# A recurrence's scan split by unit for three batches, and its last sums divided in two around clock products

## Chip, cores and metric

One Trainium2 chip. The program runs on 8 cores at once, each with its own share of the tokens. The metric is the device time of the slowest core, in microseconds.

## What is computed

The reference is one block of a language model: a mixture-of-experts feed-forward layer, an attention layer of the recurrent kind (WKV), and the same feed-forward layer again. The part that the change touches is the recurrence:

```python
def step(S, inp):
    r_t, k_t, v_t = inp
    kv = k_t[..., :, None] * v_t[..., None, :]
    o = jnp.einsum('bhi,bhij->bhj', r_t, S + u[None, :, :, None] * kv)
    S = w[None, :, :, None] * S + kv
    return (S, o)
...
o = _wkv_scan(r, k, v, w, time_first)
o = o.reshape(Bx, Tx, Cx)
y = o * g @ Wo.T
mu = jnp.mean(y, axis=-1, keepdims=True)
var = jnp.mean((y - mu) ** 2, axis=-1, keepdims=True)
return (y - mu) * jax.lax.rsqrt(var + EPS) * ln_w + ln_b
```

Inputs are 4 sequences of 256 tokens with 256 channels, 16 heads of 16 channels. Each head keeps a 16 by 16 state, which decays and takes in one outer product of key and value at every token.

## The kernel before, in words

Each core has 128 tokens of one sequence (its own) and the 128 before them (the prefix). The kernel is written out by hand: every engine has its own list of instructions, and semaphores alone tie the lists together. No planner reorders them. The stages are the first feed-forward layer (0 to 63 us in the profile), the attention layer (63 to 91) and the second feed-forward layer (91 to the end).

In the attention layer the channels lie on the partitions, in K = 2 blocks of 128 (k = 0, 1), and the tokens along a row. The state of a head is an i by j matrix; it is computed for one value channel j of all heads at a time. The 16 values of j are handled as BATCHES = 8 batches (b) of UB = 2 units (u). A unit is one j for both blocks, 2 x 128 = 256 columns; a batch is 512 columns. A batch goes through these steps:

- `spread_v` (PE): products with 0/1 matrices spread v's channel j over its head, into one of three PSUM banks (G0, G1, T0).
- `outer(b)` (DVE, L1050): keys times that bank, in place, counts up kv_done.
- `scan` (DVE, L1058): the recurrence along the tokens, by a scan instruction with the decays, from the bank into `state[b % 2]` in SBUF (in the arena `raw`), counts up scan_done. It waits until POOL has finished with the batch two before, whose state lies in the same place.
- the product with r (POOL, L483 for a whole batch, L488 for one unit): state times r, into one of three buffers `rs(b)`, counts up rs_done. The very last unit is left to DVE: `last_times_r` (L1097), two products of 128 columns, count up rs_last.
- `sum_heads(g)` (PE, L1348): group g of four takes batches 2g and 2g + 1, and sums over the 16 channels of each head by products of 128 by 32 with 0/1 columns, into the banks Y0 (k = 0) and U0 (k = 1). These two add up over all groups.

`SPLIT_AT` = 6 is the first batch that DVE and POOL handle by unit instead of whole. `keep_clock` (L1281) issues products of the identity with itself into a spare bank (U1). They compute nothing that is used; WARM_SUMS = 3 of them stand after each of the batches 5, 6 and 7 in PE's list, 6 passes each, since an fp32 product takes two passes and leaves two records.

After the last sums DVE multiplies them by the gate (`gate_sums`, L1068), PE projects (L1460 and L1464), norms follow on DVE and ACT, twelve passes of `keep_clock` and the transposes L1174 on PE, and the second feed-forward layer begins.

DVE's list around the change: for b from 1 to SPLIT_AT - 1, `outer(b + 1)`, then `scan` of b whole; then `outer(7)`; then the scans of batches 6 and 7 by unit; then `last_times_r`; then `gate_sums`. PE's list: for each b, `spread_v(b + 2)`, `sum_heads(b // 2 - 1)` if b is even and not 0, `keep_clock` if b is 5 or more; after the loop the sums of the last group.

Of the kernel before, what the change touches and what calls it, by code (L numbers as in the profile page):

```python
# [85 lines left out]
UB = 2  # L86
BATCHES = D // UB
QUADS = 4
GROUPS_OF_SUMS = D // QUADS
assert QUADS * GROUPS_OF_SUMS == D and 2 * UB == QUADS  # L90
SPLIT_AT = BATCHES - 2


C_BIAS = 0
# [38 lines left out]
def macaron(nc, x_d, w_d, aw_d, c_d, decay_rows_d, times_d, out_d):  # L133
    ctx = ExitStack()
    with ctx:
# [6 lines left out]
        def sem(name):  # L142
            return ctx.enter_context(nc.semaphore(name))
# [130 lines left out]
        def rs(b):  # L274
            return products[b % RS]


        def value_of(b, u):

            return b // 2 + QUADS * (UB * (b % 2) + u)  # L280

        def sums_of(b):

            return b // 2 + 1

        def units_of_pool(b):

            return UB - (b == BATCHES - 1)

        def values_of(b):  # L290
            return VB[b % len(VB)][:, :]

        def all_units(part):

            return part.unsqueeze(1).broadcast_to([P, UB, K, P])

        def by_unit(part):
            return part.rearrange("p (u k) t -> p u k t", k=K)
# [4 lines left out]
        def by_k(part):  # L303
# [36 lines left out]
        vb_done, kv_done, scan_done, rs_done, sum_done = (  # L340
            sem(n) for n in ("vb_done", "kv_done", "scan_done", "rs_done", "sum_done"))
# [61 lines left out]
        def _(pool):  # L403
# [74 lines left out]
            for b in range(BATCHES):  # L478
                pool.wait_ge(scan_done, b + 1)
                if b >= RS:  # L480
                    pool.wait_ge(sum_done, sums_of(b - RS))
                if b < SPLIT_AT:
                    nc.gpsimd.tensor_tensor(by_unit(rs(b)), by_unit(state[:, b % 2]), all_units(r_t[:]),  # L483
                                            ALU.mult).then_inc(rs_done, 1)
                else:
                    for u in range(units_of_pool(b)):
                        pool.wait_ge(scan_done, SPLIT_AT + (b - SPLIT_AT) * UB + u + 1)
                        nc.gpsimd.tensor_tensor(by_unit(rs(b))[:, u], by_unit(state[:, b % 2])[:, u], r_t[:],  # L488
# [258 lines left out]
        def _(dve):  # L747
# [291 lines left out]
            for m in "kr":  # L1039
                first = P if m == "k" else 0  # L1040
# [5 lines left out]
            def outer(b):  # L1046

                dve.wait_ge(vb_done, b + 1)
                bank = values_of(b).rearrange("p (u k t) -> p u k t", u=UB, k=K)
                nc.vector.tensor_tensor(bank, all_units(ks[:, :, 0:P]), bank, ALU.mult).then_inc(kv_done, 1)  # L1050

            def scan(b, first, units):

                dve.wait_ge(kv_done, b + 1)
                if b >= 2:
                    dve.wait_ge(rs_done, b - 1)
                part, cols = slice(first * K, (first + units) * K), slice(first * K * P, (first + units) * K * P)
                nc.vector.tensor_tensor_scan(  # L1058
                    state[:, b % 2, part].rearrange("p u t -> p (u t)"),
                    decay_t[:, part].rearrange("p u t -> p (u t)"),  # L1060
                    values_of(b)[:, cols], 0.0, ALU.mult, ALU.add).then_inc(scan_done, 1)
# [29 lines left out]
            def last_times_r(u):  # L1091

                b = BATCHES - 1
                dve.wait_ge(scan_done, SPLIT_AT + UB + u + 1)
                dve.wait_ge(sum_done, sums_of(b - RS))
                for k in range(K):
                    nc.vector.tensor_tensor(by_unit(rs(b))[:, u, k], by_unit(state[:, b % 2])[:, u, k], r_t[:, k],  # L1097
                                            ALU.mult).then_inc(rs_last, 1)
# [7 lines left out]
            dve.wait_ge(k_out, 1)  # L1106
            outer(0)
            scan(0, 0, UB)
            outer(1)
            for b in range(1, SPLIT_AT):  # L1110
                outer(b + 1)
                scan(b, 0, UB)
                for work in between.get(b, ()):
                    work()
            outer(BATCHES - 1)
            for b in range(SPLIT_AT, BATCHES):
                for u in range(UB):
                    scan(b, u, 1)
            last_times_r(UB - 1)
            gate_sums()  # L1120

# [39 lines left out]
        def _(pe):  # L1161
# [116 lines left out]
            def keep_clock(bank, operand, products):  # L1278

                for _ in range(products):  # L1280
                    nc.tensor.matmul(bank[:, 0:P], operand, operand, start=True, stop=True)  # L1281

            def own_project(m, bank, done):

                first = P if m in "vk" else 0
                for c in range(K):
                    for kk in range(K):
                        mm = nc.tensor.matmul(by_k(half(bank, 0))[:, c, :],
                                              aw[:, MIX.index(m), kk, c * P:(c + 1) * P],
                                              xm[m][:, kk, first:first + P], start=(kk == 0), stop=(kk == K - 1))  # L1290
                mm.then_inc(done, 1)
# [17 lines left out]
            def prefix_project(m, bank, done):  # L1309

                for kk in range(K):
                    mm = nc.tensor.matmul(half(bank, 0), xm[m][:, kk, 0:P], aw[:, MIX.index(m), kk, :],
                                          start=(kk == 0), stop=(kk == K - 1))
                mm.then_inc(done, 1)

            def spread_v(b):

                if b >= len(VB):
                    pe.wait_ge(scan_done, b - len(VB) + 1)
                pe.wait_ge(v_hi_done, 1)  # L1320
                for u in range(UB):
                    nc.tensor.matmul(half(VB[b % len(VB)], u), spread(value_of(b, u)), v_hi[:, :, 0:P],
                                     start=(u == 0), stop=False)
                pe.wait_ge(v_lo_done, 1)
                for u in range(UB):
                    mm = nc.tensor.matmul(half(VB[b % len(VB)], u), spread(value_of(b, u)), v_lo[:, :, 0:P],
                                          start=False, stop=(u == UB - 1))
                mm.then_inc(vb_done, 1)

            def sum_heads(g):  # L1330

                if g == 0:
                    pe.wait_ge(kpre_out, 1)
                for b in (2 * g, 2 * g + 1):
                    for u in range(UB):
                        last = u >= units_of_pool(b)
                        if last:
                            pass
                        elif b < SPLIT_AT:
                            pe.wait_ge(rs_done, b + 1)  # L1340
                        else:
                            pe.wait_ge(rs_done, SPLIT_AT + (b - SPLIT_AT) * UB + u + 1)
                        at = (D - 1 - value_of(b, u) % QUADS) * HEADS
                        rows = slice(value_of(b, u) // QUADS * P // QUADS, (value_of(b, u) // QUADS + 1) * P // QUADS)
                        for k in range(K):
                            if last:
                                pe.wait_ge(rs_last, k + 1)
                            mm = nc.tensor.matmul(SUMS[k][rows], sum_z[:, at:at + P // QUADS], rs(b)[:, u * K + k, :],  # L1348
                                                  start=(g == 0), stop=(g == GROUPS_OF_SUMS - 1))
                            if last:  # L1350
                                mm.then_inc(sum_done, 1)
                if not last:
                    mm.then_inc(sum_done, 1)

            def other_sums():
# [21 lines left out]
            def own_sums():  # L1377

                pe.wait_ge(ruk_done, 1)
                pe.wait_ge(g_out, 1)  # L1380
                nc.tensor.matmul(half(Y[1], 0), head_ones, own, start=True,
                                 stop=True).then_inc(diag_mm, 1)
# [52 lines left out]
            for b in range(BATCHES):  # L1435
                if b + 2 < BATCHES:
                    spread_v(b + 2)
                if b == 2:
                    pe.wait_ge(xm_g_done, 1)
                    pe.wait_ge(ffn_added, 2)  # L1440
                    own_project("g", Y[1], g_mm)
                if b == 0:
                    pe.wait_ge(xm_pre_done, 2)
                    pe.wait_ge(k_out, 1)
                    prefix_project("v", U[1], vpre_mm)
                if b == 3:
                    own_sums()
                if b == 5:
                    other_sums()
                if b and b % 2 == 0:  # L1450
                    sum_heads(b // 2 - 1)
                if b >= 5:
                    keep_clock(U[1], ident, WARM_SUMS)
                if b == 2:
                    prefix_state()
            sum_heads(GROUPS_OF_SUMS - 1)
            pe.wait_ge(wo_mid, K)
            for kk in range(K):
                pe.wait_ge(og_done, kk + 1)
# [94 lines left out]
```

## Time and profile before

| | |
|---|---|
| median of 3 runs | 124.67 us (124.58 to 125.07) |
| the profiled execution | 125.08 us |
| its span, slowest core (core 5) | 123.3 us; the cores lie from 122.1 to 123.3 |
| PE busy | 115.6 us, 94% of the span |
| DVE busy | 85.8 us, 70% |
| ACT busy | 66.4 us, 54% |
| POOL busy | 44.7 us, 36% |
| last scans to the gate product, core 5 | 83.18 to 86.99 us from the span's start |

The profile describes one execution on its slowest core. The span runs from the first to the last instruction of that core; the measured time lies 1.8 us above it. The engines are PE (TensorE), DVE (VectorE), ACT (ScalarE), POOL (GpSimd) and SP (SyncE). Matmuls are pipelined, so records of PE overlap: the time from one start to the next says how fast they follow each other, and the length of a record says how long one takes from end to end. Records of DVE overlap a little too. In a row that merges several instructions, the first number is the start of the first, and the second reaches to the end of the last.

### The profile page before, as it was taken

To read this page: it belongs to the slowest core of one execution; us is meant where nothing else is said; L and a number is where in the kernel's file an instruction comes from. 1 tells how busy PE (TensorE), PEld (TensorE's weight loads), DVE (VectorE), ACT (ScalarE), POOL (GpSimd) and SP (SyncE) were. 2 spreads that over 40 slices of the span, in tenths; PEclk is the share of its full clock that TensorE was granted. 3 is DMA by queue.
4 is the path that set the end of the run, shared out by engine and by line. 5 is a ranking of instruction groups with operands and counts; after the bars stand their busy time and mean duration, and the time that the engine had idled before them with its cause. 6 is when DMAs were issued, how large, how long until landed. Compare 5 with 4: busy or idle time off the path is not lost.

```text
span 123.3 us, 2441 instructions; the slowest of 8 cores (122.1 to 123.3 us)
## 1 busy us (share of the span) xinstructions
PE 115.6 (94%) x892; PEld 107.1 (87%) x892; DVE 85.8 (70%) x182; ACT 66.4 (54%) x125; POOL 44.7 (36%) x54
## 2 busy tenths in 40 slices
PE   5979999999999999999998998999899999999991
PEld 5859899998999999999997996687698898898990
DVE  0667999869966696659979899999477753340341
ACT  4447873497546665856945799950055323223320
POOL 4010000464336405433998367969000043033200
PEclk9999999999999999999999999999999999999999
DMA  3899997655596427994000000000000000000001
GB/s 90 160 286 284 320 266 243 182 183 170 171 230 218 161 84 228 203 315 190 5 0 0 0 3 0 5 0 3 0 0 5 0 0 0 0 0 5 0 0 43
DMA packets 4331, 12.50 MB, mean 101 GB/s; under 512 B 608, under 2 KB 1376, under 8 KB 4192
## 3 DMA queue, kind: packets, MB, share of 16 engines
q1 hardware_dynamic: 3888, 12.13, 33.8%
q10 hardware_dynamic: 432, 0.22, 0.6%
q8 instruction: 7, 0.11, 0.4%
q14 instruction: 4, 0.03, 0.1%
HBM read 12.22 MB, written 0.13 MB: 100 GB/s over the span
## 4 chain that ended last, share of the span: by engine, by line
PE 64%; DVE 15%; DMA 8%; issue 4%; POOL 4%; SPq 1%; ACT 1%; DVEq 0%; POOLq 0%
DMA raw<-in_w 8%; PE Y L1163 7%; PE Y L1165 6%; PE Y L1164 6%; PE G L1228 5%; PE U L1228 5%; DVE raw L1058 3%; POOL sil L437 3%; PE U L1163 3%; PE U L1281 3%; PE G L1165 3%; PE G L1163 3%; PE U L1165 3%; PE U L1164 3%; PE G L1164 3%
## 5 line engine op out<-in xcount | busy, mean ns | idle before, releaser
L437 POOL TENSOR_TENSOR sil<-sil,cb 128x512 f32<-128x512 f32 (+1 forms) x11 | 16.4, 1494 | 35.3 <-ACT sil L569 20.4
L799 DVE TENSOR_TENSOR w_lo<-raw,w_hi 128x1024 fp32r<-128x1024 f32 (+2 forms) x21 | 22.9, 1104 | 0.6 <-ACT w_hi L561 0.5
L1163 PE MATMUL Y<-w_hi,turned_sb 128*128 128x256 f32 x75 | 21.7, 289 | 0.3 <-DVE turned_sb L851 0.2
L1165 PE MATMUL Y<-w_lo,turned_sb 128*128 128x256 f32 x75 | 20.9, 279 | 0.0
L1164 PE MATMUL Y<-w_hi,turned_sb 128*128 128x256 f32 x75 | 20.9, 279 | 0.0
L561 ACT CAST w_hi<-raw 128x1024 fp32r<-128x1024 f32 (+2 forms) x20 | 19.1, 972 | 2.6 <-DMA raw<-in_w 2.6
L587 ACT CAST turned_sb<-T 128x512 fp32r<-128x512 f32 (+2 forms) x21 | 11.2, 540 | 10.7 <-PE T L1244 8.3
L820 DVE TENSOR_TENSOR T<-sil,U 128x512 f32<-128x512 f32 (+1 forms) x14 | 8.8, 637 | 9.3 <-POOL sil L437 9.3
L1163 PEld LDWEIGHTS Y<-w_hi,turned_sb 128*128 128x128 f32 x75 | 14.1, 189 | 1.0 <-DVE turned_sb L851 0.7
L437 POOL TENSOR_TENSOR sil<-sil,comb 128x512 f32<-128x512 f32 (+1 forms) x5 | 5.4, 1078 | 25.5 <-ACT sil L572 25.5
L1163 PE MATMUL U<-h_hi,w_hi 128*128 128x256 f32 x50 | 14.2, 283 | 0.2 <-DVE w_lo L799 0.2
L1164 PEld LDWEIGHTS Y<-w_hi,turned_sb 128*128 128x128 f32 x75 | 14.1, 188 | 0.0
L1165 PEld LDWEIGHTS Y<-w_lo,turned_sb 128*128 128x128 f32 x75 | 14.1, 188 | 0.0
L851 DVE TENSOR_TENSOR turned_sb<-T,turned_sb 128x512 fp32r<-128x512 f32 (+2 forms) x21 | 13.1, 628 | 1.1 <-ACT turned_sb L587 1.1
L1165 PE MATMUL U<-h_lo,w_hi 128*128 128x256 f32 x50 | 13.9, 278 | 0.0
L1164 PE MATMUL U<-h_hi,w_lo 128*128 128x256 f32 x50 | 13.9, 278 | 0.0
L569 ACT ACTIVATE sil<-G 128x512 f32<-128x512 f32 (+1 forms) x14 | 7.8, 556 | 10.9 <-PE G L1165 10.9
L823 DVE SCALAR_TENSOR_TENSOR raw<-U,rstd,sil 128x512 f32<-128x512 f32 (+2 forms) x7 | 4.9, 695 | 12.0 <-POOL sil L437 11.4
L1163 PE MATMUL G<-h_hi,w_hi 128*128 128x256 f32 x44 | 12.4, 282 | 0.0
L1165 PE MATMUL G<-h_lo,w_hi 128*128 128x256 f32 x44 | 12.2, 278 | 0.0
L1164 PE MATMUL G<-h_hi,w_lo 128*128 128x256 f32 x44 | 12.2, 278 | 0.0
L1163 PEld LDWEIGHTS U<-h_hi,w_hi 128*128 128x128 f32 x50 | 9.4, 187 | 0.4 <-issue 0.3
(212 smaller groups left out, 273.8 us busy)
## 6 DMA issues: line engine op xcount, KB each, us to landing
raw<-in_w SPq DMA_DIRECT2D x15, 512.0 KB, 5.5
aw<-in_aw SPq DMA_DIRECT2D x1, 1280.0 KB, 10.4
raw<-in_w SPq DMA_DIRECT2D x3, 384.0 KB, 7.1
raw<-in_w SPq DMA_DIRECT2D x3, 256.0 KB, 3.8
cst<-in_consts SPq DMA_DIRECT2D x1, 514.5 KB, 6.5
x<-in_x ACTq DMA_DIRECT2D x1, 128.0 KB, 3.1
x<-in_x SPq DMA_DIRECT2D x1, 128.0 KB, 2.9
power_t<-in_decay_rows SPq DMA_DIRECT2D x1, 128.0 KB, 6.3
```

Of the source, the lines that this page charges most:

```text
L437: nc.gpsimd.tensor_tensor(by, by, weight, ALU.mult).then_inc(scaled_done, 1)
L561: nc.scalar.copy(piece(w_hi, i), raw[:, i % RAW, 0:n]).then_inc(hi_done, 1)
L569: nc.scalar.activation(sil[:, s % SR, 0:n], G[s % 2][:, 0:n], ACT.Silu).then_inc(sil_done, 1)
L587: nc.scalar.copy(it_hi[:, slot, at:at + n], src).then_inc(it_hi_done, 1)
L799: nc.vector.tensor_tensor(piece(w_lo, i), raw[:, i % RAW, 0:n], piece(w_hi, i).bitcast(F32), ALU.subtract).then_inc(lo_done, 1)
L820: nc.vector.tensor_tensor(inter_of(s), sil[:, s % SR, 0:n], U[s % 2][:, 0:n], ALU.mult).then_inc(inter_done, 1)
L823: nc.vector.scalar_tensor_tensor(out=inter_of(s), in0=U[s % 2][:, 0:n], scalar=rstd[:, N_F2 % 2:N_F2 % 2 + 1], in1=sil[:, s % SR, 0:n], op ...
L851: nc.vector.tensor_tensor(it_lo[:, slot, at:at + n], src, it_hi[:, slot, at:at + n].bitcast(F32), ALU.subtract).then_inc(it_lo_done, 1)
L1163: nc.tensor.matmul(out, m_h, w_h, start=first, stop=False)
L1164: nc.tensor.matmul(out, m_l, w_h, start=False, stop=False)
L1165: return nc.tensor.matmul(out, m_h, w_l, start=False, stop=last)
L1228: nc.tensor.matmul(out, h_hi[:, k, 0:P], columns(part, c, gu)[:, k, :], start=(k == 0 and part is w_hi), stop=False)
```

## The change

It does three things. `SPLIT_AT` becomes 5, so batch 5 too is scanned and multiplied by r by unit; `outer(6)` and `outer(7)` now stand inside the loop over the split batches, and the scan's wait for POOL counts units from batch 7 on. `sum_heads` gets an argument `parts` that says which of the group's two batches it sums. And the last group is summed in two calls: batch 6 in the pass of the loop for b = 7, ahead of the clock products there, and batch 7 after the loop.

```diff
-SPLIT_AT = BATCHES - 2
+SPLIT_AT = BATCHES - 3
...
             def scan(b, first, units):
 
                 dve.wait_ge(kv_done, b + 1)
-                if b >= 2:
+                if b >= SPLIT_AT + 2:
+                    dve.wait_ge(rs_done, SPLIT_AT + (b - 2 - SPLIT_AT) * UB + first + units)
+                elif b >= 2:
                     dve.wait_ge(rs_done, b - 1)
...
                 b = BATCHES - 1
-                dve.wait_ge(scan_done, SPLIT_AT + UB + u + 1)
+                dve.wait_ge(scan_done, SPLIT_AT + (b - SPLIT_AT) * UB + u + 1)
...
-            outer(BATCHES - 1)
             for b in range(SPLIT_AT, BATCHES):
+                if b + 1 < BATCHES:
+                    outer(b + 1)
                 for u in range(UB):
                     scan(b, u, 1)
             last_times_r(UB - 1)
...
-            def sum_heads(g):
+            def sum_heads(g, parts=range(UB)):
...
-                for b in (2 * g, 2 * g + 1):
+                for b in (2 * g + part for part in parts):
                     for u in range(UB):
                         last = u >= units_of_pool(b)
...
-                if not last:
+                if not last and 1 in parts:
                     mm.then_inc(sum_done, 1)
...
                 if b and b % 2 == 0:
                     sum_heads(b // 2 - 1)
+                if b == BATCHES - 1:
+                    sum_heads(GROUPS_OF_SUMS - 1, (0,))
                 if b >= 5:
                     keep_clock(U[1], ident, WARM_SUMS)
...
-            sum_heads(GROUPS_OF_SUMS - 1)
+            sum_heads(GROUPS_OF_SUMS - 1, (1,))
             pe.wait_ge(wo_mid, K)
```

PE's list, from behind the sums of batches 4 and 5 to the output projection, before:

```order
L1281 MATMUL U<-ident 128x128 x6
L1348 MATMUL Y<-raw,cst 32x128 [waits rs_done]
L1348 MATMUL U<-raw,cst 32x128
L1348 MATMUL Y<-raw,cst 32x128 [waits rs_done]
L1348 MATMUL U<-raw,cst 32x128
L1348 MATMUL Y<-raw,cst 32x128 [waits rs_done]
L1348 MATMUL U<-raw,cst 32x128
L1348 MATMUL Y<-raw,cst 32x128 [waits rs_last]
L1348 MATMUL U<-raw,cst 32x128 [waits rs_last]
L1460 MATMUL T<-aw,raw 128x256 [waits og_done,wo_mid]
```

and now (the same code, its lines numbered 3 to 5 higher):

```order
L1284 MATMUL U<-ident 128x128 x3
L1351 MATMUL Y<-raw,cst 32x128 [waits rs_done]
L1351 MATMUL U<-raw,cst 32x128
L1351 MATMUL Y<-raw,cst 32x128 [waits rs_done]
L1351 MATMUL U<-raw,cst 32x128
L1284 MATMUL U<-ident 128x128 x3
L1351 MATMUL Y<-raw,cst 32x128 [waits rs_done]
L1351 MATMUL U<-raw,cst 32x128
L1351 MATMUL Y<-raw,cst 32x128 [waits rs_last]
L1351 MATMUL U<-raw,cst 32x128 [waits rs_last]
L1465 MATMUL T<-aw,raw 128x256 [waits og_done,wo_mid]
```

Three of the six clock products have moved from ahead of batch 6's sums to behind them, ahead of batch 7's.

DVE's list at the last batches, before:

```order
L1050 TENSOR_TENSOR G<-raw,G 128x512 [waits vb_done]
L1058 SCALAR_TENSOR_TENSOR raw<-decay_t,T 128x512 [waits rs_done,kv_done]
L1050 TENSOR_TENSOR G<-raw,G 128x512 [waits vb_done]
L1058 SCALAR_TENSOR_TENSOR raw<-decay_t,G 128x256 [waits rs_done,kv_done] x4
L1097 TENSOR_TENSOR raw<-raw,r_t 128x128 [waits sum_done,scan_done]
```

and now:

```order
L1050 TENSOR_TENSOR G<-raw,G 128x512 [waits vb_done]
L1060 SCALAR_TENSOR_TENSOR raw<-decay_t,T 128x256 [waits rs_done,kv_done] x2
L1050 TENSOR_TENSOR G<-raw,G 128x512 [waits vb_done]
L1060 SCALAR_TENSOR_TENSOR raw<-decay_t,G 128x256 [waits rs_done,kv_done] x4
L1099 TENSOR_TENSOR raw<-raw,r_t 128x128 [waits sum_done,scan_done]
```

One scan of 512 columns has become two of 256; the outer products keep their places. On POOL the product of batch 5 with r is likewise two instructions of 256 columns in place of one.

## Rows read from the trace of the kernel before

**Rows 1.** The page: PE's busy time, and its granted clock in 40 slices.
```profile
PE 115.6 (94%) x892; PEld 107.1 (87%) x892; DVE 85.8 (70%) x182; ACT 66.4 (54%) x125; POOL 44.7 (36%) x54
...
PEclk9999999999999999999999999999999999999999
```
**Rows 2.** The chain of waits, 80 to 92 us: start us, us, what.
```profile
86.73 0.23 PE U L1348 x5
...
86.99 0.30 DVE raw L1068
...
87.43 1.10 PE T L1460 x4
...
89.39 1.34 PE U L1281 x12
90.73 0.22 PE T L1174 x2
```
**Rows 3.** Timeline of DVE: start us, us, engine, line, operation, out<-in, count.
```profile
81.47 1.21 DVE L1058 TENSOR_TENSOR_SCAN raw<-decay_t,T 128x512 f32<-128x512 f32 x1
82.60 0.67 DVE L1050 TENSOR_TENSOR G<-raw,G 128x512 f32<-128x512 f32 x1
83.18 2.41 DVE L1058 TENSOR_TENSOR_SCAN raw<-decay_t,G 128x256 f32<-128x256 f32 x4
85.62 0.85 DVE L1097 TENSOR_TENSOR raw<-raw,r_t 128x128 f32<-128x128 f32 x2
...
89.78 0.48 DVE L1128 SCALAR_TENSOR_TENSOR h<-T,rstd,raw 128x256 f32<-128x256 f32 x1
```
**Rows 4.** Timeline of DVE in narrow stretches, for single instructions.
```profile
83.77 0.66 DVE L1058 TENSOR_TENSOR_SCAN raw<-decay_t,G 128x256 f32<-128x256 f32 x1
...
85.62 0.65 DVE L1097 TENSOR_TENSOR raw<-raw,r_t 128x128 f32<-128x128 f32 x1
```
**Rows 5.** Timeline of POOL, the last row from a narrow stretch.
```profile
80.72 1.27 POOL L483 TENSOR_TENSOR raw<-raw,r_t 128x512 f32<-128x512 f32 x1 [0.39 <-DVE raw L1058]
82.76 1.26 POOL L483 TENSOR_TENSOR sil<-raw,r_t 128x512 f32<-128x512 f32 x1 [0.77 <-DVE raw L1058]
84.03 2.09 POOL L488 TENSOR_TENSOR raw<-raw,r_t 128x256 f32<-128x256 f32 x3
...
85.39 0.72 POOL L488 TENSOR_TENSOR raw<-raw,r_t 128x256 f32<-128x256 f32 x1
```
**Rows 6.** Timeline of PE; 82.98 is the last of the six of 82.43, alone.
```profile
82.43 0.83 PE L1281 MATMUL U<-ident 128*128 128x128 f32 x6
...
82.98 0.28 PE L1281 MATMUL U<-ident 128*128 128x128 f32 x1
83.19 0.42 PE L1348 MATMUL Y<-raw,cst 128*32 128x128 f32 x4
83.43 0.40 PE L1348 MATMUL U<-raw,cst 128*32 128x128 f32 x4
84.08 0.42 PE L1348 MATMUL Y<-sil,cst 128*32 128x128 f32 x4 [0.25 <-POOL sil L483]
84.32 0.40 PE L1348 MATMUL U<-sil,cst 128*32 128x128 f32 x4
84.64 1.60 PE L1281 MATMUL U<-ident 128*128 128x128 f32 x12
86.18 0.44 PE L1348 MATMUL Y<-raw,cst 128*32 128x128 f32 x7
...
86.53 0.42 PE L1348 MATMUL U<-raw,cst 128*32 128x128 f32 x5
```
**Rows 7.** Groups of PE's instructions, 0 to 5 us, shapes apart: busy us, mean ns.
```profile
L1281 PE MATMUL U<-decay_t 128*128 128x128 f32 x16 | 3.8, 431 | 1.5 <-POOL decay_t L408 1.5
```
**Rows 8.** Busy time of each engine from 87.40 to 91.00, and the granted clock.
```profile
core 5: us, PE busy (x) PEld busy (x) DVE busy (x) ACT busy (x) POOL busy (x), PEclk, DMA share, GB/s
87.40:91.00 3.60, 3.57 (x24) 3.39 (x25) 1.96 (x7) 0.31 (x2) 0.00 (x0) 1.00 0.00 0
```

## The prediction

> **What bounds the kernel now.** I read the page first. PE is busy 94% of the span, every slice of its clock line reads 9 [rows 1], and a gain or loss has to pass through PE's queue. Then the chain of waits, over the stretch that the change touches [rows 2]: it runs from the last sums of the heads (PE, U L1348) into the gate product (DVE, L1068), back to PE for the output projection (L1460, L1464), through twelve passes of clock products (L1281) to the transposes. Three things are to be seen. DVE's gate product starts at 86.99, 0.03 us after the last sum's end (86.73 + 0.23). From 87.43 PE has no gap: busy 3.57 of the 3.60 us from 87.40 to 91.00 [rows 8]. And the norm that feeds the transposes at 90.73 is done on DVE at 90.26 (89.78 + 0.48) [rows 3], so behind 87.43 the chain is PE's own order. Hence whatever moves the end of the last sums moves the end of the kernel by the same amount; all later waits hang on it, and no load is in flight there.
>
> So the question is what sets the end of the last sums, 86.95 by their records (86.53 + 0.42) [rows 6]. DVE, POOL and PE run side by side here. DVE goes without a pause: outer product 0.58 to 0.60 from start to start, whole scan 1.13 (81.47 to 82.60), a scan by unit 0.58 to 0.59 (83.18, 83.77) [rows 3, 4]. POOL multiplies by r: 1.26 for a whole batch, then three units 0.68 apart, 0.72 each: 84.03, 84.71, 85.39 [rows 5]. PE sums what POOL has done, with clock products between; one fp32 product is two passes and two records.
>
> **How long PE's pieces take** [rows 6]. These are the prices of everything below.
> - Inside a fill of clock products one pass follows another by 0.11 (six take 0.83, less the 0.28 of one, over five).
> - From the last fill pass to the first sum: the six end at 83.26, so the last starts at 82.98, and the sums at 83.19, 0.21 later, though their data was there since 81.99 (POOL, 80.72 + 1.27 [rows 5]). Again 0.21 ahead of 86.18: the twelve end at 86.24, the last starts at 85.97.
> - From the last sum pass to the first fill pass: the eight of batch 5 run 84.08 to 84.72; the last, if as long as a fill pass, starts at 84.44, the fill at 84.64: 0.20.
> - Eight passes of one batch: 0.64 from first start to last end (83.19 to 83.83; 84.08 to 84.72).
> - A fill of six that follows sums: twelve took 1.60, less six at 0.11 is 0.93, so 0.65 from first start to last start.
> - Sixteen passes of batches 6 and 7 together: 86.18 to 86.95, 0.77. They go to different column tiles and overlap, so the second batch cost just 0.13 more than one.
>
> The 86.18 is ambiguous by itself: POOL's last product ends at 86.12 (84.03 + 2.09), 0.06 ahead, and an end on POOL is answered by PE within 0.06 elsewhere too (82.76 + 1.26 = 84.02, then 84.08) [rows 5, 6]. It may be that POOL released it and the exit from a fill costs only the 0.11 of a pass; then my sum below loses 0.10 at the exit. I take 0.20, since 83.19 shows it with nothing to wait for. The Trainium skill speaks to this (TensorEngine Tiling (Array Packing), Key Properties): changing the tiling mode, as between the full-array fill and the 128 by 32 sums, drains the engine, while changing the tile inside a mode does not. By that rule the sum keeps 0.20 at each change, +0.55; with a free change it would be about +0.25 (0.10 off the exit, 0.09 off the entry, and 0.10 by which the twelve passes ran longer than eleven spacings). The trace agrees with the rule at 83.19 and at 84.64.
>
> **The change, part by part.**
> *Scan.* Batch 5 goes in two scans. One whole scan was 1.13 from start to start, two by unit are 0.59 + 0.58 = 1.17 [rows 3, 4]: DVE +0.04, outer(7) at 82.64, batch 6's scans at 83.22 and 83.80, batch 7's at 84.39 and 84.97. Nothing leaves DVE. The order of outer products is as before, and the new wait of batch 7's first scan asks only for unit 0 of batch 5's r product, which comes at 82.95, long before 84.39. Behind it stand the last scan and DVE's own r products, with no wait added.
> *POOL.* Batch 5's r product becomes two of 0.68 to 0.72 in place of 1.26: +0.1 of work, started earlier. Unit 0's scan ends at 82.14, POOL starts 0.08 later (as 82.68 to 82.76) at 82.22; unit 1 at 82.90, done 83.63. POOL now idles until batch 6's first scan ends (83.22 + 0.68 = 83.90), starts at 83.98, then 84.66 and 85.34. So batch 6 is complete at 85.39 (was 85.44) and batch 7's unit 0 at 86.07 (was 86.12): a gain of 0.05, all that the scan split gives.
> *DVE's last product* starts at 85.66 but, as before (start 85.62, end 86.27 [rows 4], POOL's end 86.12), should end 0.15 after POOL's last, at 86.22, and the second 0.20 later (86.47 [rows 3]), at 86.42. Not on the path below.
> *PE.* The fill of twelve is cut in two of six, and batch 6's sums stand between. PE's queue is in order, so I walk it. Batch 5's last sum pass starts at 83.63 (end of unit 1's product) + 0.05 (PE's answer) + 0.36 (84.08 to 84.44) = 84.04 (was 84.44). Fill one: 84.24, last start 84.89. Batch 6's sums could start at 85.09, but unit 1 is there only at 85.39: PE reaches it at 85.44, last pass starts at 85.80. Change of mode: fill two at 86.00, last start 86.65. Change of mode: batch 7's sums at 86.85. All their data is there since 86.42. One batch takes 0.64: end 87.49.
> Before: 86.95. **Sum: +0.54**, made of a start 0.67 later (86.85 against 86.18), less 0.13 since only one batch is summed there. What hid the twelve fill passes before was that PE had nothing to do until POOL's 86.12; now six of them stand behind a wait that ends at 85.39, and their cover has only 0.7 us left, where sums, two changes of mode and the fill need 1.4.
> *Rest.* No product, DMA or load is added; PE executes the same number of passes. DVE and PE behind 87 shift whole.
>
> The profiled execution took 125.08 for a span of 123.3; with the term it would take 125.6. The median of the runs, 0.4 below that execution, becomes 124.67 + 0.55 = **125.2**. About 0.5% (0.62 us) is what a measurement of this kernel can tell from no change, so my forecast lies just inside.
> Bounds of the unknown: +0.25 (free change of mode) to +0.75 (each of the two new changes costs a further 0.10, as when a sum's first passes go less well packed).
>
> **Rivals.**
> 1. *The second fill is hidden (not slower).* If PE reached batch 7's sums by 86.12, POOL's last product and DVE behind it would set the end, and these come 0.05 earlier: 124.6. For it: before, twelve passes cost nothing, PE being ready just as the data came. It decides if the second fill ends before 86.1, thus if batch 6's unit 1 is ready by 84.65; it would need POOL 0.7 us earlier than its three products of 0.68 behind a scan at 83.90 allow. Against it: rows 5. In this rival the two engines' port matters: DVE's first product with both inputs in SBUF took 0.65 beside POOL [rows 4], and the second, of the same size, was over 0.20 after it. The Trainium skill (SBUF — State Buffer, Who interferes with whom) says that such a DVE instruction is blocked whole by a GpSimd one that reads SBUF; the trace agrees, and so no DVE gain can be had ahead of POOL's end.
> 2. *The clock falls.* The fills hold PE's clock, and the change spreads them. The passes at the start of the program take 431 ns each where later ones take 0.28, and sixteen of them 3.8 us [rows 7], 0.24 apiece, about twice the spacing of 0.11, as at the lower level of 1.2 GHz. If that came for the 3.6 us from 87.4 [rows 8] it would cost up to 3.6: 127 to 128.8. Against it: fills of the same number of passes, the gap ahead of 87.43 unchanged, no new gap over 0.4 us, and a granted clock of 1.00, the level of 2.4 GHz, behind all gaps of that size now [rows 8].
> 3. *The change does little:* the two fills overlap the waits better than I walk it and half of the cost goes: +0.27, 124.9. It lies in the forecast's range.
>
> **Chances.** Forecast with its range, +0.25 to +0.75 (rival 3 in it): 0.83. Rival 1: 0.10. Rival 2: 0.03. The rest 0.04, costs that I don't see, mostly above. Of the 0.83 I put 0.34 above +0.62, for the sum is near the bound and the measurement blurs it; with rival 2 and half of the rest, slower is 0.39. Faster by over 0.62 us has no mechanism; only the noise and what I don't see give it 0.04. The remaining 0.57 is the same. Range 124.5 to 125.9: rival 1 with some spread below, +0.75 with the spread of the runs (0.4) above; only the clock case is left out.
>
> **What would show it.** Right: fill passes of L1284 between two groups of sums, the second beginning near 86.0; batch 7's sums at about 86.85 by the same clock, all data long there; DVE idle ahead of the gate product 1.1 us in place of 0.5; POOL's last product 0.05 earlier; the stretch behind unchanged in length. Wrong: the last sums start within 0.1 of POOL's or DVE's last product (rival 1), or the L1284 passes take over 400 ns (rival 2), or the changes of mode take 0.11.

## The result, and the profile after

The changed kernel takes 125.41 us (median of 6 runs, 125.21 to 125.50), the kernel before 124.63 (6 runs, 124.54 to 125.07). The ratio of the changed kernel's time to that of the kernel before, run beside it, is 1.0048, 95% interval 1.0031 to 1.0065: 0.6 us slower by the ratio, just inside the 0.5% that the prediction took as its bound. The two medians lie further apart, 0.8 us. The interval leaves no room for a gain. The profiled execution took 125.5, its slowest core (core 7) has a span of 123.7.

The page's lines that answer to [rows 1]: PE's busy time is 0.4 us longer, and the granted clock did not move.

```profile
PE 116.0 (94%) x892; PEld 107.2 (87%) x892; DVE 85.6 (69%) x183; ACT 66.5 (54%) x125; POOL 45.5 (37%) x55
...
PEclk9999999999999999999999999999999999999999
```

Lines of the chain of waits of the changed kernel, 84 to 88 us (start us, us, what), against [rows 2]:

```profile
84.11 0.86 PE U L1284 x6
84.98 0.34 PE Y L1351 x2
...
85.64 0.22 PE U L1351 x2
85.86 0.86 PE U L1284 x6
86.73 0.35 PE Y L1351 x4
87.08 0.28 PE U L1351 x4
...
87.41 0.30 DVE raw L1070
```

As listed, the chain never leaves PE between the first fill and the gate product; the wait for POOL's second unit of batch 6, read from the timelines below, lies inside it. The second fill of clock products stands in it between two groups of sums. Before, the last group started within 0.06 of POOL's last product.

The timelines of DVE and of POOL, against [rows 3] and [rows 5]:

```profile
81.17 1.26 DVE L1060 TENSOR_TENSOR_SCAN raw<-decay_t,T 128x256 f32<-128x256 f32 x2
82.35 0.67 DVE L1050 TENSOR_TENSOR G<-raw,G 128x512 f32<-128x512 f32 x1
82.93 2.41 DVE L1060 TENSOR_TENSOR_SCAN raw<-decay_t,G 128x256 f32<-128x256 f32 x4
85.37 0.84 DVE L1099 TENSOR_TENSOR raw<-raw,r_t 128x128 f32<-128x128 f32 x2
87.41 0.29 DVE L1070 TENSOR_TENSOR raw<-Y,g_t 128x128 f32<-128x128 f32 x1 [1.19 <-PE U L1351]
```
```profile
82.02 1.41 POOL L488 TENSOR_TENSOR sil<-raw,r_t 128x256 f32<-128x256 f32 x2 [0.32 <-DVE raw L1060]
83.78 2.09 POOL L488 TENSOR_TENSOR raw<-raw,r_t 128x256 f32<-128x256 f32 x3 [0.34 <-DVE raw L1060]
```

And that of PE, against [rows 6]:

```profile
83.49 0.41 PE L1351 MATMUL Y<-sil,cst 128*32 128x128 f32 x2
83.73 0.38 PE L1351 MATMUL U<-sil,cst 128*32 128x128 f32 x2
84.04 0.94 PE L1284 MATMUL U<-ident 128*128 128x128 f32 x6
84.91 0.41 PE L1351 MATMUL Y<-raw,cst 128*32 128x128 f32 x2
...
85.24 0.30 PE L1351 MATMUL Y<-raw,cst 128*32 128x128 f32 x1
...
85.48 0.38 PE L1351 MATMUL U<-raw,cst 128*32 128x128 f32 x2
85.79 0.94 PE L1284 MATMUL U<-ident 128*128 128x128 f32 x6
86.66 0.42 PE L1351 MATMUL Y<-raw,cst 128*32 128x128 f32 x4
86.90 0.40 PE L1351 MATMUL U<-raw,cst 128*32 128x128 f32 x4
```

How to read it: POOL ends batch 6 at 85.18 (83.78, one spacing of 0.68 and one unit of 0.72), and 0.06 later, at 85.24, PE takes its second unit. The last of its four passes starts at 85.59 (85.48 and one spacing of 0.11), the change of mode follows, the six fill passes start at 85.79 and the last group at 86.66. POOL's last product had been there since 85.87 (83.78 + 2.09) and DVE's since 86.21 (85.37 + 0.84). So everything that batch 7's sums need lies ready for 0.45 us while PE computes filler.

The cores start this stage at slightly different times, as they did before, so the two traces are best compared from one common point. I take the start of batch 5's first scan on DVE, which lies 10.33 behind the first scan of the layer in both, and measure to the gate product: 86.99 - 81.47 = 5.52 before [rows 2, 3], 87.41 - 81.17 = 6.24 after. **The stretch is 0.7 us longer.** Behind it the length is the same: from the gate product to the end of the span 36.3 us in both (123.3 - 86.99, 123.7 - 87.41). Where PE was busy before [rows 8], it still is, at the same granted clock:

```profile
core 7: us, PE busy (x) PEld busy (x) DVE busy (x) ACT busy (x) POOL busy (x), PEclk, DMA share, GB/s
87.80:91.40 3.60, 3.56 (x24) 3.38 (x25) 1.97 (x7) 0.30 (x1) 0.00 (x0) 1.00 0.00 0
```

### The profile page after: what moved, and what is told of

Read it like the earlier page. It is cut to its first block, busy times and chain, and to the rows that moved or that the text cites. A ratio compares the mean times of both kernels' runs of the same rounds, so it can differ in the third digit from the quotient of the medians.

```text
span 123.7 us, 2444 instructions; the slowest of 8 cores (122.3 to 123.7 us)
## 1 busy us (share of the span) xinstructions
PE 116.0 (94%) x892; PEld 107.2 (87%) x892; DVE 85.6 (69%) x183; ACT 66.5 (54%) x125; POOL 45.5 (37%) x55
## 4 chain that ended last, share of the span: by engine, by line
PE 67%; DVE 11%; POOL 6%; issue 6%; DMA 5%; ACT 3%; SPq 0%; DVEq 0%; POOLq 0%
PE Y L1166 7%; PE Y L1168 6%; PE Y L1167 6%; PE G L1231 5%; DMA raw<-in_w 5%; PE U L1231 5%; PE U L1284 3%; POOL sil L437 3%; PE U L1166 3%; PE G L1166 3%; PE G L1168 3%; PE U L1168 3%; PE G L1167 3%; PE U L1167 3%; DVE w_lo L799 2%
## 5 line engine op out<-in xcount | busy, mean ns | idle before, releaser
L437 POOL TENSOR_TENSOR sil<-sil,cb 128x512 f32<-128x512 f32 (+1 forms) x11 | 17.0, 1547 | 34.4 <-ACT sil L569 19.8
```

Of the source, the lines that this page charges most:

```text
L437: nc.gpsimd.tensor_tensor(by, by, weight, ALU.mult).then_inc(scaled_done, 1)
```

## The experiments

Each of e1 to e12 was timed in five rounds beside the kernel before; e1 to e8 ran on one chip, e9 to e12 on another. "Gate" is the stretch defined above, from batch 5's (first) scan to the gate product, in its trace: the time of the stage without what the rest of the program adds. It is the sharper of the two measures, since the intervals of the ratio are 0.1 to 0.2% wide to either side, while the gates of the eight cores of one trace differ by 0.02 at most (5.52 to 5.54 before, 6.23 to 6.24 in the changed kernel). Each is from one execution, on its slowest core.

| kernel | fill passes ahead of batch 6's sums + between the groups | ratio, 95% interval | gate, us |
|---|---|---|---|
| before | 12 + 0 | 1 | 5.52 |
| changed | 6 + 6 | 1.0048 (1.0031 to 1.0065) | 6.24 |
| e1, no fill between | 6 + 0 | 0.9999 (0.9985 to 1.0014) | 5.50 |
| e2, fill first | 12 + 0 | 0.9996 (0.9983 to 1.0009) | 5.50 |
| e3, sums divided alone | 6 + 6 | 1.0063 (1.0041 to 1.0085) | 6.23 |
| e4, split alone | 12 + 0 | 1.0004 (0.9992 to 1.0015) | 5.49 |
| e5, five and one | 10 + 2 | 1.0042 (1.0029 to 1.0056) | 5.91 |
| e6, three and six | 6 + 12 | 1.0115 (1.0095 to 1.0135) | 6.90 |
| e7, fill in the sums' mode | 6 + 6 | 0.9999 (0.9983 to 1.0015) | 5.50 |
| e8, before without fills | 0 + 0 | 0.9992 (0.9981 to 1.0003) | 5.45 |
| e9, before, r in PSUM | 12 + 0 | 1.0002 (0.9988 to 1.0017) | 5.53 |
| e10, changed, one wait on POOL | 6 + 6 | 1.0052 (1.0034 to 1.0070) | 6.21 |
| e11, three together | 6 + 0 | 0.9987 (0.9972 to 1.0003) | 5.46 |
| e12, e11 without fills | 0 + 0 | 0.9998 (0.9981 to 1.0014) | 5.47 |

(The kernel before has only one group of sums at the end; "ahead of batch 6's" counts the fills behind batch 5's sums. Six more stand ahead of those in all kernels with fills.)

**e1: the changed kernel without the fill between the two groups.**

```diff
-                if b >= 5:
+                if 5 <= b < BATCHES - 1:
                     keep_clock(U[1], ident, WARM_SUMS)
```

> The changed kernel without the three clock products between the sums of batch 6 and batch 7 (the three after batch 6's place stay, so three fewer in all). If they are what costs (the theory): batch 7's sums start with POOL's last product, at about 0.05 us behind its end, and the last sums end within 0.1 us of where they ended before; time within 0.1% of the kernel before (ratio 1.000), 0.6 us under the changed kernel. If the cost lies in the scan split on DVE and POOL (rival): it stays at +0.5 to +0.6 us, ratio 1.004 to 1.005. If the clock needs them (rival): passes behind 87 us take over 400 ns and the time is 1 us or more above the kernel before.

The time is that of the kernel before. Timeline of PE in this kernel, where batch 5's scan starts at 81.08:

```profile
84.82 0.41 PE L1351 MATMUL Y<-raw,cst 128*32 128x128 f32 x2
...
85.39 0.38 PE L1351 MATMUL U<-raw,cst 128*32 128x128 f32 x2
85.83 0.45 PE L1351 MATMUL Y<-raw,cst 128*32 128x128 f32 x3
...
86.18 0.42 PE L1351 MATMUL U<-raw,cst 128*32 128x128 f32 x3
```

PE stands ready after batch 6's last pass and takes up batch 7 at 85.83, when POOL delivers it. The whole cost of the change is gone with three products that compute nothing. Summing batch 6 early gives almost nothing back: the gate is 0.02 shorter than before.

**e2: the same number of clock products, all ahead of batch 6's sums.**

```diff
                 if b and b % 2 == 0:
                     sum_heads(b // 2 - 1)
-                if b == BATCHES - 1:
-                    sum_heads(GROUPS_OF_SUMS - 1, (0,))
                 if b >= 5:
                     keep_clock(U[1], ident, WARM_SUMS)
+                if b == BATCHES - 1:
+                    sum_heads(GROUPS_OF_SUMS - 1, (0,))
```

> The changed kernel with the same number of clock products, but the three of the last pass put ahead of batch 6's sums, so that twelve passes stand together as before. Theory (what costs is their place behind a wait that ends at 85.4): they are done before POOL's last product again, ratio 1.000 to 1.001. Rival (the number of calls, the split scan or the divided sums as such): +0.5 us as in the changed kernel.

No cost again. So it is neither the number of filler products nor the divided call of the sums, but the place of the filler behind a wait. (e7 adds that the filler's shape counts too.)

**e3 and e4: the change's two halves, one at a time.** e3 divides the sums with `SPLIT_AT` at 6:

```diff
-SPLIT_AT = BATCHES - 3
+SPLIT_AT = BATCHES - 2
```

> The changed kernel with SPLIT_AT back at 6: only the last group's sums are divided, with clock products between. Theory: the whole cost is here. Batch 6 is complete at 85.44, batch 7's sums start at about 86.86, the gate product 0.6 us later than before; ratio 1.0045 to 1.0055. Rival (the scan split costs): ratio 1.000 to 1.001.

e4 splits the scan and keeps one call for the last sums:

```diff
-                if b == BATCHES - 1:
-                    sum_heads(GROUPS_OF_SUMS - 1, (0,))
...
-            sum_heads(GROUPS_OF_SUMS - 1, (1,))
+            sum_heads(GROUPS_OF_SUMS - 1)
```

> The changed kernel with the last group's sums in one call behind all clock products: only the scan and the product with r are split for batch 5. Theory: -0.05 us by the prediction's walk; with POOL's answer to the first unit at 0.16 us, as the changed kernel's trace shows, in place of the 0.08 of the prediction, +0.04. Ratio 0.9995 to 1.0005. Rival (the scan split costs): 1.003 or more.

The division of the sums carries the whole cost (gate 6.23), the split of the scan costs and gives nothing that can be told (5.49). The ratio of e3, 1.0063, lies above the 1.0045 to 1.0055 expected, but its interval takes those in, and the gate is that of the changed kernel. The timeline of PE in e3 shows that it gets there by another path than the changed kernel:

```profile
84.66 0.94 PE L1284 MATMUL U<-ident 128*128 128x128 f32 x6
85.53 0.42 PE L1351 MATMUL Y<-raw,cst 128*32 128x128 f32 x4
85.77 0.39 PE L1351 MATMUL U<-raw,cst 128*32 128x128 f32 x4
86.09 0.94 PE L1284 MATMUL U<-ident 128*128 128x128 f32 x6
86.96 0.42 PE L1351 MATMUL Y<-raw,cst 128*32 128x128 f32 x4
```

With batch 5 whole, the first fill starts later (84.66 - 81.48 = 3.18 behind batch 5's scan, against 84.04 - 81.17 = 2.87 in the changed kernel), and its end, not POOL, releases batch 6's sums at 85.53, both units at once. In the changed kernel the first fill is earlier, and POOL's second unit sets the pace instead. The second fill starts 4.61 behind the scan in e3 and 4.62 in the changed kernel. So PE's earlier start behind batch 5 was lost in the wait for batch 6.

**e5 and e6: the dose.** Five clock products ahead and one between, and three ahead and six between:

```diff
-                    keep_clock(U[1], ident, WARM_SUMS)
+                    keep_clock(U[1], ident, {6: 5, 7: 1}.get(b, WARM_SUMS))
```

> The changed kernel with the six clock products divided five and one: one product (two passes) between batch 6's and batch 7's sums. Theory (each pass 0.11 us on the path, each change of mode 0.20): batch 7's sums start 0.45 us earlier than in the changed kernel, about 0.2 us later than before; the gate product then +0.2 to +0.3 us against before, ratio 1.002. Rival (the cost is the division of the sums, not the fill's length): the same as the changed kernel, 1.0045 or more.

```diff
-                    keep_clock(U[1], ident, WARM_SUMS)
+                    keep_clock(U[1], ident, {7: 6}.get(b, WARM_SUMS))
```

> The changed kernel with six clock products between in place of three (three more in all). Theory: six more passes at 0.11 us, all on the path: +0.67 us over the changed kernel, +1.3 us over before, ratio 1.010 to 1.011. Rival (POOL or DVE sets the end): under 0.1 us more than the changed kernel.

e6 is what the walk gives: six more passes, gate +0.66 (6.90 - 6.24), 0.11 each, and the ratio moves from 1.0048 to 1.0115. Timeline of PE in e6:

```profile
85.55 0.38 PE L1351 MATMUL U<-raw,cst 128*32 128x128 f32 x2
85.86 1.60 PE L1284 MATMUL U<-ident 128*128 128x128 f32 x12
87.40 0.42 PE L1351 MATMUL Y<-raw,cst 128*32 128x128 f32 x4
```

e5 missed its expectation: its ratio, 1.0042 (1.0029 to 1.0056), is above the 1.002 expected and does not differ from that of the changed kernel, so the smaller dose is told by the gate alone. There it gained 0.33 over the changed kernel where I expected 0.45, and is 0.39 above before where I expected 0.2 to 0.3. Timeline of PE in e5, where batch 5's scan starts at 81.43:

```profile
85.61 0.42 PE L1351 MATMUL Y<-raw,cst 128*32 128x128 f32 x4
...
86.18 0.49 PE L1284 MATMUL U<-ident 128*128 128x128 f32 x2
86.59 0.42 PE L1351 MATMUL Y<-raw,cst 128*32 128x128 f32 x4
```

Ten passes now run in the first fill, and batch 6's sums start at 85.61, both units together, 4.18 behind batch 5's scan, where the changed kernel gets its second unit at 4.07 (85.24 - 81.17). So 0.1 of the gain was paid back ahead. Even one product between the groups costs 0.4 us against none (5.91 against 5.50). From batch 6's last sum pass (85.98) to batch 7's first (86.59) it is 0.61, and 0.40 of that are the two changes of mode.

**e7: the same six passes between the groups, in the mode of the sums.** They go to the last column tile of 32, in the spare bank:

```diff
-                if b >= 5:
+                if 5 <= b < BATCHES - 1:
                     keep_clock(U[1], ident, WARM_SUMS)
+                if b == BATCHES - 1:
+                    for _ in range(WARM_SUMS):
+                        nc.tensor.matmul(U[1][3 * P // 4:P, 0:P], ident[:, 0:P // 4], ident, start=True, stop=True)
```

> The changed kernel with the three clock products between the two groups of sums taken as 128 by 32 products in the last column tile, so that PE's mode does not change around them; the number of passes is the same. They compute nothing that is used. Theory (a change of mode costs 0.20 against 0.11, and a slow second pass 0.10): the last sums are 0.3 us earlier than in the changed kernel, ratio 1.002 to 1.003. Rival (a change of mode is free): as the changed kernel, 1.005.

Not 0.3 us better than the changed kernel but the whole 0.7. Timeline of PE in e7:

```profile
85.52 0.30 PE L1351 MATMUL Y<-raw,cst 128*32 128x128 f32 x1
85.53 0.30 PE L1461 MATMUL U<-ident 128*32 128x128 f32 x1
85.54 0.27 PE L1351 MATMUL U<-raw,cst 128*32 128x128 f32 x1
...
85.87 0.27 PE L1351 MATMUL U<-raw,cst 128*32 128x128 f32 x1
85.89 0.49 PE L1461 MATMUL U<-ident 128*32 128x128 f32 x3
86.21 0.44 PE L1351 MATMUL Y<-raw,cst 128*32 128x128 f32 x3
```

The first filler pass (L1461) starts 0.01 behind the first pass of batch 6's second unit, in another column tile, and runs beside it. Three of the six run beside sums in this way, the other three while PE waits for POOL, and batch 7's sums start 4.75 behind batch 5's scan (86.21 - 81.46), as in e1 (85.83 - 81.08). Filler in the full array has to wait until the sums are issued, with 0.20 in front and 0.20 behind; filler in the sums' own mode, in a tile of its own, is free here. My expectation had it one pass after another.

**e8: the kernel before without its nine clock products.**

```diff
-                    keep_clock(U[1], ident, WARM_SUMS)
+                    keep_clock(U[1], ident, 0)
```

> The kernel before without any of the nine clock products of this stage. If they hold the clock: passes behind 83 us at over 400 ns, and 1 us or more slower. If the sums and spreads hold it by themselves: the last sums start at POOL's last product as before; with batch 6 summed as it comes the last group is 0.1 us shorter, ratio 0.999 to 1.000.

The clock stays without them. Timeline of PE, with the longest wait that is now bare and the last group, and busy time by stretch, both of e8:

```profile
83.97 0.42 PE L1348 MATMUL Y<-sil,cst 128*32 128x128 f32 x4 [0.90 <-POOL sil L483]
...
86.07 0.44 PE L1348 MATMUL Y<-raw,cst 128*32 128x128 f32 x3
...
86.42 0.42 PE L1348 MATMUL U<-raw,cst 128*32 128x128 f32 x3
```
```profile
82.00:84.00 2.00, 1.10 (x15) 0.71 (x14) 2.00 (x4) 0.00 (x0) 1.34 (x2) 1.00 0.00 0
...
88.00:92.00 4.00, 3.89 (x28) 3.60 (x27) 2.62 (x10) 1.47 (x4) 0.00 (x0) 1.00 0.00 0
```

PE is busy for 1.10 of 2 us from 82 to 84, and the granted clock is 1.00 there and behind. So these nine products, three of which cost 0.7 us once they stood on the path, bought no clock that the runs show: in all 12 runs of e8 every core's mean granted clock is 0.997 or more. The clock products behind the gate product were still there, so e8 says nothing of those.

e8 also settles the 86.18 that the prediction called ambiguous. The last group starts 4.71 behind batch 5's scan with the fills (86.18 - 81.47) and without them (86.07 - 81.36). So POOL's last product released it before, and the fill of twelve ended just in time.

**e9: DVE's last products with r from PSUM, in the kernel before.** ACT copies r_t into a free half of bank T1 (`z_sums`) while it is idle:

```diff
+            act.wait_ge(sm_done, 1)
+            nc.scalar.copy(z_sums, r_t[:].rearrange("p k t -> p (k t)")).then_inc(r_again, 1)
             load_table(4, ACT.Sqrt)
...
                 dve.wait_ge(sum_done, sums_of(b - RS))
+                dve.wait_ge(r_again, 1)
                 for k in range(K):
-                    nc.vector.tensor_tensor(by_unit(rs(b))[:, u, k], by_unit(state[:, b % 2])[:, u, k], r_t[:, k],
+                    nc.vector.tensor_tensor(by_unit(rs(b))[:, u, k], by_unit(state[:, b % 2])[:, u, k], by_k(z_sums)[:, k],
                                             ALU.mult).then_inc(rs_last, 1)
```

> The kernel before, with a copy of r_t that ACT puts into a free half of a PSUM bank (T1) while it is idle; DVE's own last products with r read that copy, so they have one SBUF input in place of two. If DVE's first product took 0.65 us because POOL held the shared port (theory): both products last some 0.3 us, start to end about 0.5 us in all, and are done at about 5.3 us after the start of the outer product of batch 6 in place of 5.6. The sums still start with POOL's last product, and the gate product comes 0.00 to 0.05 us earlier; ratio 0.999 to 1.001. If the 0.65 had another cause (rival), the first product stays at 0.6 us or more.

Timeline of DVE in e9:

```profile
85.81 0.48 DVE L1101 TENSOR_TENSOR raw<-raw,T 128x128 f32<-128x128 f32 x2
87.19 0.29 DVE L1071 TENSOR_TENSOR raw<-Y,g_t 128x128 f32<-128x128 f32 x1 [0.89 <-PE U L1352]
```

Timeline of PE in e9, and the second of DVE's two products in the kernel before, alone:

```profile
86.37 0.45 PE L1352 MATMUL Y<-raw,cst 128*32 128x128 f32 x8
86.61 0.42 PE L1352 MATMUL U<-raw,cst 128*32 128x128 f32 x8
```
```profile
86.19 0.28 DVE L1097 TENSOR_TENSOR raw<-raw,r_t 128x128 f32<-128x128 f32 x1
```

Both products take 0.48 together where they took 0.85 [rows 3]. Beside POOL the first took 0.65 with both inputs in SBUF [rows 4]; the second, the same in size and operands but begun after POOL's end at 86.12, took 0.28; and with one SBUF input fewer both are as short beside POOL's product, which in e9 runs until 86.32. So it is the two SBUF inputs beside POOL's product that cost the time, as rival 1 has it. How whole the blocking is stays open: a product of 0.28 held until 86.12 would have ended at 86.40, and the first ended at 86.27.

For the kernel it is worth nothing. PE's last group starts with POOL's last product either way (4.71 behind batch 5's scan in both, 86.37 - 81.66 in e9). Its sums then end 0.11 earlier than before (5.37 in place of 5.48 behind that scan), but the gate product does not follow: it starts 0.16 behind their end in place of 0.04, and DVE waits 0.89 in place of 0.52.

**e10: one wait less on POOL, in the changed kernel.**

```diff
-                pool.wait_ge(scan_done, b + 1)
+                if b < SPLIT_AT:
+                    pool.wait_ge(scan_done, b + 1)
```

> The changed kernel without POOL's first wait on the scan's counter for the split batches (the wait by unit behind it covers it), so that less stands between the scan's signal and POOL's product. Theory: the 0.16 us from the signal of a split batch's first scan to POOL's start falls to 0.07 to 0.10, batch 6 is complete 0.06 to 0.09 us earlier and the gate product with it: ratio 1.004, against 1.0048 for the changed kernel. Rival (the 0.16 belongs to POOL after an idle time): unchanged, 1.0048.

The gate is 0.03 shorter (6.21), of 0.06 to 0.09 expected, and POOL answers batch 6's first scan after 0.14 (scan 83.07 and 0.68, product 83.89), in place of 0.17. The ratio cannot tell it. POOL's answer to the first scan of a split batch stays slower than the 0.08 to a whole batch's; why, beyond that 0.03, stays open.

**e11 and e12: what is left when the costs are taken out.** e11 is the changed kernel with the edits of e1, e9 and e10. e12 also sets the remaining `keep_clock` calls of this stage to 0 products.

> The changed kernel without the clock products between the two groups, with one wait on POOL's side and with r in PSUM for DVE's last products. Theory: POOL's last product ends 0.05 us earlier than before, 8 passes of sums follow it in 0.65 us, and the gate product starts 0.05 to 0.15 us earlier than before; ratio 0.999 to 1.000. Rival (what was left out held the clock, or DVE's wait for r costs): 1.001 or more.

> As the one before, and without the other six clock products of this stage too. Theory (they hide and hold nothing here): the same as the one before within 0.05 us, ratio 0.999 to 1.000, granted clock 1.00 behind. Rival (the clock falls where nothing fills PE's waits): passes of over 400 ns behind the gate product, 1 us or more.

Gates of 5.46 and 5.47 against 5.52: no more than e8 has (5.45) by leaving out the nine products alone. The edits of e9 and e10 together gain 0.04 on e1 (5.50). The ratios, 0.9987 (0.9972 to 1.0003) and 0.9998 (0.9981 to 1.0014), do not tell either from the kernel before. No version here beats it measurably.

## Why the prediction came out as it did

- **What bounds the stage, and that its end moves the kernel's one for one: right.** The stretch behind the gate product is 36.3 us in both, and in e6, with a gate of 6.90, it is 36.3 too (124.4 - 88.14).
- **The scan's split, +0.04 on DVE: right.** Batch 6's first scan starts 1.76 behind batch 5's (82.93 - 81.17), forecast 1.75 (83.22 - 81.47).
- **POOL's answer, 0.08: missed.** The term "POOL starts 0.08 later (as 82.68 to 82.76)" came from a whole batch. In the changed kernel batch 6's first scan by unit ends at 83.61 (82.93 + 0.68), and POOL starts at 83.78: 0.17. That put PE's second unit, the second fill and the last sums 0.1 late: the last group starts 5.49 behind batch 5's scan, forecast 5.38. A part of it, 0.03, is the extra wait (e10). The gain of 0.05 from an earlier POOL, "all that the scan split gives", did not come either: POOL's last product ends 4.70 behind batch 5's scan (85.87 - 81.17), before 4.65 (86.12 - 81.47), forecast 4.60.
- **The second fill on PE's path, with its prices: right.** 0.20 in (85.59 to 85.79), 0.66 from the first to the last of the six passes (85.79 to 86.45, forecast 0.65), 0.21 out (86.45 to 86.66), 0.64 for one batch (86.66 to 87.30). e1, e2 and e3 show that this is where the cost lies; e6 confirms the price of a pass. The Trainium skill (TensorEngine Tiling (Array Packing), Key Properties) says that a change of mode drains the engine; the trace agrees, with 0.20 and 0.21 here, and in e7, where the mode is kept, neither is there.
- **The price of the last group up to the gate product: missed by 0.07.** The sum took 0.64 for one batch and carried over the 0.03 between the last sum's end and the gate product; the measured answer is 0.11 (87.30 to 87.41). It also took the second batch's sums to be worth 0.13, the difference of 0.77 and 0.64. They are not: in e9, with DVE's products early, sixteen passes take 0.66 (86.37 to 87.03), and in e1, with them late, the eight of one batch take 0.77 (85.83 to 86.60). So it was DVE's late product that made the 0.77, and not the second batch. What holds, in every trace where the last group starts by itself, is the time from its first pass to the gate product: 0.81 before (86.99 - 86.18) and 0.82 in e9, with sixteen passes; 0.75 in the changed kernel (87.41 - 86.66) and 0.74 or 0.75 in e1, e3, e5 to e8 and e10 to e12, with the eight of batch 7, whether DVE's last product came late or had long been there. So one batch fewer was worth 0.06 and not 0.13. That is also all that e8 gains, and why e1, whose last group starts 0.04 later than before (4.75 against 4.71), has 0.02 left. Why the gate product does not come earlier when the sums do is not shown.
- **The sum.** +0.54 forecast by the walk, +0.55 in the total; the stretch grew by 0.72, the difference being the 0.11 and the 0.07 above. Timed, it is 0.6 (0.0048 of 124.63), with an interval from 0.4 to 0.8 that holds both. The forecast's sum lay 0.07 under the bound of 0.62, the trace's 0.7 lies over it, and the ratio of 1.0048 just under it again: on which side of that bound the result falls is within the measurement, and that it fell on the forecast's side is in part luck.
- **Rivals.** The hidden fill (rival 1) did not occur, but its arithmetic is that of e1 and e2: POOL's last product sets the end, and the time is that of before. Its 0.05 of gain was too good: the trace gives 0.02. That DVE's product loses time beside POOL with two SBUF inputs is shown by e9; that no gain for DVE can be had ahead of POOL's end holds only for such products, and where e9 got one, it did not reach the gate. The clock (rival 2) did not fall, not even without the nine products (e8). Rival 3, half of the cost hidden, did not occur: the stretch grew by more than the walk has, not less.

## What to carry to other kernels

A filler product in the full array costs nothing only as long as the engine would otherwise wait for something that comes later still. Cutting a block of filler in two and putting real work with a wait between the halves moves the second half behind that wait: before doing so, add up from the wait's end, with every change of the array's mode, and see if it still ends before the next data. And ask first if the filler is needed at all: here nine products could go without the clock falling. Where some must stay, it can take the shape of the products around it and a tile that they don't use, which cost nothing in e7. And price a group up to the instruction that waits for it, not up to the end of its own records: the two did not move together here.

## What the runs showed of the hardware

- Between full-array products and 128 by 32 products of the same kind, PE's starts lie 0.20 to 0.21 us apart, at every one of the changes read here, against 0.11 inside a run. A fill that follows sums also takes 0.66 from its first to its last of six starts (85.79 to 86.45), where one that follows products in the full array takes 0.55 (82.43 to 82.98) [rows 6]. Passes in different column tiles start 0.01 apart and run beside each other (85.52, 85.53, 85.54 in e7).
- A DVE product of 128 by 128 with two SBUF inputs took 0.65 us beside POOL's product and 0.28 after its end; with one input from PSUM both products of the pair took 0.48 together.
- DVE's gate product started 0.74 or 0.75 us behind the first of the eight passes of the last group, whether these ended 0.64 us (changed kernel) or 0.77 us (e1) behind it.
- POOL answered DVE's signal after 0.17 us at the first product of a split batch, which the program puts behind three waits, and after 0.08 at a whole batch's, behind two. Taking one of the three away gave back 0.03.
